# Last feed-forward: one shared unit ahead of the expert tiles, seven behind them

## The edit

`FIRST` goes from 2 to 1. Unit 1's hidden layer, activation, split, second product and addition leave the head on all engines; the loops of the tail now begin with unit 1. There ScalarE instead of GpSimd makes the first part of its split hidden layer. The additions of gathered rows stay with the same units (3 to 6) as before.

```diff
--- before.py
+++ after.py
@@ -1927,7 +1927,7 @@
 
         attn_done = sem("attn_done")
         DU = ES * B
-        FIRST = 2
+        FIRST = 1
 
         def from_zero(name):
             return sem(name), 0
@@ -2500,7 +2500,6 @@
                 if q == 18:
                     x_biases(pe, 1, 6)
 
-            d_hidden(pe, 1)
             pe.wait_ge(attn_done, 1)
             x_logits(pe, 2, 6)
             second(0, range(2))
@@ -2509,9 +2508,7 @@
                 if j == 0:
                     second(0, range(2, QT))
             x_turn(pe, 2, 6)
-            second(1, range(2))
             x_logits(pe, 3, 6)
-            second(1, range(2, QT))
             x_turn(pe, 3, 6)
             wait_from(pe, XT["tab"], 64)
             for q in range(3):
@@ -2580,7 +2577,6 @@
                                ).then_inc(XT["silu"][0], 1)
 
             d_silu(act, 0, range(2, 4))
-            d_silu(act, 1)
             x_logits_out(act, 2, 6)
             for j in range(2):
                 ln_high(act, 3, B - 1, j, 7)
@@ -2611,8 +2607,6 @@
             for m in range(4):
                 high_hidden(pool, DM, memD, 0, 0, m, 4, DM["act"])
             ln_rstd(pool, 3, [B - 1])
-            for m in range(4):
-                high_hidden(pool, DM, memD, 1, 1, m, 4, DM["act"])
             x_scatter(pool, 1)
             for g in range(2):
                 x_gather(pool, g)
@@ -2684,7 +2678,6 @@
             ln_moments(dve, 3, [B - 1])
             low(0)
             ln_scale(dve, 3, B - 1)
-            low(1)
             for j in range(2):
                 ln_low(dve, 3, B - 1, j, 7)
             x_logits_in(dve, 2, 6)
@@ -2695,7 +2688,6 @@
             x_marked(dve, 2)
             x_members(dve, 2, B - 1)
             x_weights(dve, 2)
-            add_second(1)
             x_logits_in(dve, 3, 6)
             x_greatest(dve, 3)
             x_probabilities(dve, 3)
@@ -2715,7 +2707,7 @@
                 low(u)
                 if u > FIRST:
                     add_second(u - 1)
-                n = XT_N + u - FIRST - 1
+                n = XT_N + u - 3
                 if n >= XT_N and n < XT_N + 4:
                     dve.wait_ge(x_done[3], 2 * u)
                     for k in range(TOP1):
```

## The computation

```python
probs = softmax(xf @ router_w + router_b)
tw, ti = top_k(probs, 8)
tw = tw / sum(tw)
...
    h = silu(xf @ W1 + B1) @ W2 + B2                 # for each of 64 experts
    cw = sum(where(ti == e, tw, 0.0))
    acc = acc + cw[:, None] * h
...
def shared_mlp(W1, B1, W2, B2):                       # 256 -> 512 -> 256
    return silu(xf @ W1 + B1) @ W2 + B2
shared = sum(vmap(shared_mlp)(sw1, sb1, sw2, sb2))    # 2 shared experts
out = x + routed + shared
```

## The kernel as it stood

| | before |
|---|---|
| median of 3 runs | 1397.46 us |
| profiled execution: its own time / its span | 1403.52 us / 1401.3 us |
| granted TensorE clock, mean | 0.974 |
| PE busy | 1290.4 us (92%) |
| DVE busy | 983.5 us (70%) |
| ACT busy | 879.2 us (63%) |
| POOL busy | 436.3 us (31%) |
| chain that ended last: PE / DVE / DMA / ACT / issue | 66% / 14% / 7% / 5% / 5% |

### Profiler output for the unedited kernel

How to read it: one execution, slowest core, us unless ns; L and a number is a source line. 1 busy time by engine, 2 the same in 40 slices (tenths; PEclk the granted TensorE clock), 3 DMA queues, 4 the chain that set the end, 5 groups by cost and what they waited for, 6 DMA issues and landing times.

```text
span 1401.3 us, 28443 instructions
## 1 busy us (share of the span) xinstructions
PE 1290.4 (92%) x9262; PEld 997.0 (71%) x9262; DVE 983.5 (70%) x2775; ACT 879.2 (63%) x2147; POOL 436.3 (31%) x457
## 2 busy tenths in 40 slices
PE   7999998997999979999999999999978999988993
PEld 6899897885556656667676666666676777777893
DVE  7767764465656768887788887988547655777665
ACT  5556664334766656777787785778436777777540
POOL 0000001234055160610001000677206763454574
PEclk9999999999999999999999999999989999999997
DMA  9522200413365230332632400232356887888343
GB/s 349 201 77 74 76 24 17 164 76 121 132 194 192 75 95 3 111 102 99 202 126 87 159 17 9 76 122 84 133 201 225 298 290 231 255 268 259 102 133 98
DMA packets 147627, 194.65 MB, mean 139 GB/s; under 512 B 14639, under 2 KB 129941, under 8 KB 146453
## 3 DMA queue, kind: packets, MB, share of 16 engines
q1 hardware_dynamic: 132117, 150.79, 32.3%
q0 software_dynamic: 15360, 41.96, 9.3%
HBM read 107.77 MB, written 84.93 MB: 138 GB/s over the span
## 4 chain that ended last, share of the span: by engine, by line
PE 66%; DVE 14%; DMA 7%; ACT 5%; issue 5%; POOL 1%; ACTq 1%; SPq 0%; DVEq 0%; POOLq 0%
PE PS L72 9%; PE PS L73 8%; PE PS L74 8%; PE PS L3292 7%; DMA xt_z<-zs 6%; PE PS L1416 6%; PE PS L3264 5%; PE PS L2471 3%; PE PS L3279 3%; PE PS L2492 3%; PE PS L3307 3%; PE PS L1432 2%; DVE a_pt L971 2%; PE PS L1310 2%; PE PS L2461 2%
## 5 line engine op out<-in xcount | busy, mean ns | idle before, releaser
L3414 ACT ACTIVATE c_pt<-PS 100x512 f32<-100x512 f32 x256 | 138.8, 595 | 92.3 <-PE PS L3279 91.7
L3405 ACT ACTIVATE c_pr<-c_sm,c_mn 128x400 f32<-128x400 f32 x256 | 158.8, 626 | 18.1 <-DVE c_mn L3554 18.1
L3554 DVE CUSTOM_DVE_ANT_0 c_sm<-PS,c_mw 128x400 f32<-128x400 f32 x256 | 136.0, 568 | 11.1 <-PE PS L3264 9.7
L2471 PE MATMUL PS<-xt_zt,xt_w1c 128*128 128x128 f32 x760 | 124.0, 287 | 9.2 <-ACT xt_w1c L2569 5.5
L3292 PE MATMUL PS<-c_pt,c_v 100*64 100x512 f32 x512 | 125.8, 613 | 0.0
L3264 PEld LDWEIGHTS PS<-c_k,c_q 64*128 64x128 f32 x768 | 63.0, 189 | 82.9 <-issue 49.8
L2492 PE MATMUL PS<-xt_w,xt_h 128*128 x380 | 116.2, 388 | 3.7 <-DVE xt_y L2658 3.6
L2471 PEld LDWEIGHTS PS<-xt_zt,xt_w1c 128*128 128x128 f32 x760 | 102.7, 197 | 20.8 <-ACT xt_w1c L2569 19.2
L3264 PE MATMUL PS<-c_k,c_q 64*128 64x400 f32 x768 | 106.3, 382 | 9.2 <-DVE c_mn L3554 8.6
L449 POOL TENSOR_TENSOR rs<-ve,halfneg 128x4 f32<-128x4 f32 x12 | 13.8, 1147 | 321.0 <-DVE ve L464 228.3
L3563 DVE TENSOR_SCALAR c_pr<-c_pr,c_rl 128x400 f32<-128x400 f32 x256 | 106.8, 459 | 4.5
(11 more groups left out here) (407 smaller groups left out, 3488.2 us busy)
## 6 DMA issues: line engine op xcount, KB each, us to landing
ys<-xt_y SPq DMA_DIRECT2D x190, 128.0 KB
xt_z<-zs SPq DMA_DIRECT2D x46, 512.0 KB
zs<-x_zero SPq DMA_DIRECT2D x14, 1536.0 KB, 6.9
xt_w<-x_w SPq DMA_DIRECT2D x4, 2048.0 KB, 15.3
a_cT<-ctxT SPq DMA_DIRECT2D x4, 1601.0 KB
a_raw_nat<-ctx SPq DMA_DIRECT2D x4, 1536.0 KB
zs<-e_zero SPq DMA_DIRECT2D x2, 2944.0 KB, 19.4
ys<-e_y SPq DMA_DIRECT2D x46, 128.0 KB
```

What stands on the lines that cost most here:

```text
L2471: last = pe.matmul(PS[:, 2 + q % 2, 0:P], xt_w1c[q % 3][:, k, :], xt_zt[q % 4][:, k, :], start=k == 0, stop=k == KD - 1)
L3405: act.activation(c_pr[s % 3][h][:, :], c_sm[h][:, :], ACT.Exp, bias=c_mn[:, s % 4, h:h + 1], scale=-1.0, accum_out=c_l[:, s % 4, h:h + 1]) ...
L3414: act.activation(c_pt[u % 2][0:KW, :, :, i * P + r * DH:i * P + (r + 1) * DH].rearrange("p h t q -> p (h t) q"), PS[0:KW, BT + r, :].rearr ...
L3554: dve.tensor_tensor_reduce(c_sm[h][:, :], PS[:, BS + h, 0:WIN], c_mw[:, b * QT + i, :], 1.0, BIG, ALU.add, ALU.min, c_mn[:, s % 4, h:h + 1 ...
```

## Measured

New time over old: 1.0055, so slower.

The kernel after took 1408.92 us, the median of 11 runs (1403.82 to 1415.75); the kernel before, in the same comparison, took 1398.4 us (11 runs, 1395.11 to 1404.83). The ratio is 1.0055 with a 95% interval of 1.0034 to 1.0076, which on 1398.4 us is 7.7 us slower, between 4.8 and 10.6 us. The two medians themselves lie 10.5 us apart, at the upper end of this interval. The profiled execution of the kernel after took 1404.16 us, with a span of 1402.1 us, and is one of its quickest; that of the kernel before, with 1403.52 us, is one of its slower ones. So their spans differ by 0.8 us only, and the two traces are to be compared stage by stage.

A forecast was written before the change was run, and what follows sets the result against it. Bounds: a chain through TensorE, ScalarE and VectorE in the head, a tile loop moving with it, and TensorE in the full tail. 1397.46 + 11.6 (tail) - 6.3 (head) = 1402.8 us, range 1400.0 to 1405.8.

The forecast's parts named there:

- The price in the tail: Tail of shared units, TensorE busy 20.00 of 20 us: added unit 1 is paid in full, about 11.6 us.
- additions of gathered rows would stay hidden: Tail: sums over gathered rows stay at the same units, so the end moves by only about 11.6 us.
- The saving in the head: Head, about 1004 to 1036 us: removing unit 1's matmuls, casts and additions saves 6.3 us, the rest having filled waits.
- the turn of batch 3's logits: Head: without unit 1 it waits for batch 2's marks, done at 1024.84, so it can begin 7.1 us earlier.
- the transfers: Second limit: expert tables and first chunks keep DMA busy 28.6 us from about 1004; may delay the loop a microsecond or so.
- the clock: Second 20 us stretch: clock, 0.78 there, not likely to rise with less matmul work; no separate size given.
- The other side: Head: unit 1 costs say 13.5 us through low clock and held-back ScalarE and transfers; 1395.6 us; faster by over 0.2%: chance 0.07.

## Looking back

### Why the prediction was right in its direction and too low

**The main cause.** The last part of the program, in which the shared units follow each other, has no free time on TensorE (20.00 of 20 us busy), and the unit moved there costs 11.2 us: from the first to the last addition it takes 71.1 us in place of 59.9. The part ahead of the expert tiles, from which the unit was taken, became only 4.2 to 4.8 us shorter, because most of the unit's work had stood in waits there and because part of what stayed behind now ran at a lower TensorE clock. The experiments show both sides. With unit 1 left out altogether the kernel took 1397.83 us, 4.3 us less than the kernel before beside it; the kernel after took 1409.01 us on the same chip, 11.2 us more than the one without the unit. The sum, about +7 us, is what both comparisons of the change measured (+7.7 and +7.0 us).

**The price in the tail** was forecast as 11.6 us, from the distance of two additions in the kernel before. It measured 11.2 us: the added step was 11.6 us, and a later one shrank from 13.3 to 12.9 us. The forecast that the additions of gathered rows would stay hidden was right: between the last shared addition and the end nothing changed (the 32 last additions of rows took 16.96 us before and 16.92 us after).

**The saving in the head**, the stage between attention and the expert tiles, was forecast as 6.3 us and measured 4.8 and 4.2 us in two traces of the kernel after; this is the term that was mis-sized. The forecast said that without unit 1 the turn of batch 3's logits would wait for the marks of batch 2 (VectorE's note of the experts that each row goes to), and took the time of those marks, and the rate of the matmuls behind them, unchanged from the kernel before. The turn itself doesn't wait for the marks: it began 7.5 us earlier, counted from the end of attention. What waits for them are the matmuls behind it that rank the marks, and from there the saving shrank. With the marks as early as before, the rank matmuls 0.35 us behind them, and these as quick as before, the head would have been 7.4 us shorter, an estimate from the times in the two traces. But the marks began 22.1 us after the end of attention in place of 20.6 (23.1 in the second trace), and the way through the rank matmuls took 2.4 us in place of 1.3 (2.0 in the second trace); together that took 2.6 and 3.2 us of the 7.4. The forecast had set aside 0.8 us, for the transfers.

The reason is TensorE's clock. The hidden layer of unit 1 had kept TensorE at work while VectorE and GpSimd prepared unit 0. Without it TensorE stood idle for 5.6 us, in place of 1.5, its granted clock fell (0.76 from 1008.3 to 1017.8 us), and the second product of unit 0, which stands ahead of the marks in the chain, began with matmuls 0.21 us apart, not 0.12. With the hidden layer's matmuls put back on TensorE alone to fill its wait, their results unused, the clock stayed at 1.00 over that product, the marks came at 20.3 us and the head was 27.2 us. The Trainium skill, "TensorE: Matmul & The Clock Gate", in its part on the clock gate, has the array at 1.2 GHz after idle time and at 2.4 GHz after sustained work; the trace agrees, with matmuls of 256 columns 0.21 us apart after the wait and 0.12 us apart some 5 us later. The prediction had said of the clock only that it would not rise in the stretch where it was low already; it had not asked where less work would let it fall.

How much this costs varies. With unit 1 left out altogether, and so with the same head and the same idle time of 5.6 us, the marks came at 21.4 us, the rank matmuls ran at a granted clock of 1.00, and the head was 6.6 us shorter than before. So the forecast 6.3 us lies inside what one program's head gave back in three traces, 4.2 to 6.6 us, and above both traces of the kernel that was forecast. That the low clock over the rank matmuls (0.50 and 0.60 in those two traces) comes from the missing unit is not shown. The effect of the filled wait shows in the trace of the head alone: in time the kernel with it, 1407.22 us, can't be told from the kernel after beside it, 1409.01 us.

**The other side** that the prediction named, that unit 1 costs some 13.5 us in the head, so that the time falls to 1395.6 us, did not come: leaving the unit out altogether gained 4.3 us (1.7 to 7.0).

**The transfers** were named in the prediction as a second limit of a microsecond or so. They set when the first chunk of rows can be used: TensorE could begin with it 25.2 us after the end of attention in the kernel after, in the one without unit 1 and in the one with the wait filled, though the chunk's loads were issued at 15.8, 15.1 and 14.0 us. TensorE waited for it for 0.4 us in the kernel after and for 2.1 and 3.3 us in the other two, but nearly all of that ran beside a longer chain through VectorE and ScalarE: from VectorE's copy of the ranks to the first expert matmul it was 4.7 us in the first two, as in the kernel before, and 5.2 us with the wait filled. So the transfers cost the kernel after nothing that its trace shows, and 0.5 us where the rest of the head was quickest. The Trainium skill, "DMA: Bandwidth & Descriptors", in its section on queues, rings and completion order, says that each DMA engine consumes the descriptors of a queue in ring order; the three landings agree, as the chunk stood in SyncE's queue behind 8 MB of expert tables issued at the end of attention.

**The range** ended at 1405.8 us and the median was 1408.92 us. The forecast difference, +5.3 us, is inside the measured interval of 4.8 to 10.6 us and 2.4 us below its middle; the head that saved less accounts for 1.5 to 2.1 us of that, and the tail's 0.4 us goes the other way. The two medians lie 10.5 us apart, which is more than head and tail explain (6.4 and 7.0 us in the two traces). The range itself was too narrow: it was laid around three runs of the kernel before that lay within 1.4 us, while its eleven runs spread over 9.7 us, with a median 0.9 us higher, and those of the kernel after over 11.9 us. In the five traces the tile loop differs by up to 8.1 us and all before the end of attention by up to 3.3 us.

**What stays open.** The loop measured 261.8 to 269.9 us in five traces, and no run here tells whether a shorter head makes it a little longer. The two traces with the shortest heads (27.8 and 27.2 us) have the longest loops (266.1 and 269.9 us), and the one without unit 1 is only 4.3 us faster than the kernel before with a head 6.6 us shorter; but the interval of that difference reaches 7.0 us. For the change itself it matters little: the kernel after has a loop no longer than before in both of its traces. Nor was it shown what makes one loop, or one run, longer than another. A run's time goes with its mean granted clock: of the 24 runs of the kernel before, the seven at 0.979 and 0.980 took 1396.9 to 1402.4 us and the eight at 0.972 to 0.974 took 1402.0 to 1408.1 us. Whether the clock makes the time, or longer waits elsewhere lower the clock, no run tells.

### What to carry to other kernels

A block of work is worth in each place what it adds to that place's chain, not its own length: unit 1 cost 11.2 us where TensorE was never idle and 4.3 us where it stood among waits, so moving it to the full stage was a loss from the start. When work that fills a wait is taken away, ask too what the wait does to the clock of the work behind it; here marks and rank matmuls that came or ran later at the low clock took 2.6 and 3.2 us of a possible 7.4 us in two traces. A wait in a trace is a loss only where no longer chain runs beside it: TensorE's 2.1 us of waiting for the first chunk of rows cost nothing. And before a forecast of a few microseconds is given a range, the spread of the runs has to be known better than three runs tell it.

### What the runs showed of the hardware

After idle times of 5.59, 5.61 and 5.87 us TensorE ran its next 13, 20 and 25 matmuls 0.21 us apart, the lower of its two rates, although it had no gap between them; the granted clock over this product was 0.80, 0.76 and 0.63, and the marks behind it came 14.1, 14.8 and 15.5 us after its start. With 1.0 and 1.5 us of idle time ahead of it they came after 12.8 us.

Some microseconds later, after pauses of 1.35, 0.91 and 1.6 us, the same ten rank matmuls ran at a granted clock of 0.50 and 0.60 in the two traces of one kernel and at 1.00 in a kernel with the same head.

A load issued into a busy queue could be used at the same time, 25.2 us after the end of attention, whether it was issued 14.0 or 15.8 us after it: an earlier issue, gained by a faster TensorE, bought a longer wait. That wait ran beside other work and lengthened the head by 0.5 us at most.
